# A layernorm loop with its statistics one tile less ahead, and attention scores woven in every 12 projection matmuls instead of every 15

## The chip, the cores and the metric

The kernel runs on the 8 cores of one Trainium2 chip, with the same program on each. Every core has half of one sequence: four sequences of 2048 tokens, 1024 query tokens per core. Nothing is exchanged between cores. The metric is the device time of the slowest core in microseconds (us), as the median of the runs.

## The reference

One transformer layer on x of shape [4, 2048, 2048], in float32:

```python
xn = layernorm(x)                          # no scale, no shift, eps 1e-5
q, k, v = xn @ Wq.T, xn @ Wk.T, xn @ Wv.T  # 16 heads of 128
attn = softmax(q @ k.T / sqrt(128)) @ v
ffn = xn @ W_base.T + b_base
e = argmax(xn @ router_W.T)                # one of 8 experts per token
ffn += 2.0 * ((xn @ A[e].T) @ Bw[e].T)     # rank 16
out = x + attn @ Wo.T + ffn
```

## The kernel before

The kernel is written engine by engine. A small class, `Prog`, records instructions in the order of the Python code, one list for each engine, and works out the semaphore waits from the names of the buffers that each instruction reads and writes. Each engine then runs its own list strictly in order. So where a line stands in the Python code decides its place on its engine.

**Opening (lines 262 to 344).** The 2048 tokens of the sequence are 16 tiles of 128 tokens x 2048 channels, 1 MB each. `ln_stats(tc)` issues the load of tile tc on SP's queue (L267), then four bn_stats (L271) and one bn_aggr (L275) on VectorE (DVE), then Ln and Exp on ScalarE (ACT; L277, L280) for the reciprocal standard deviation in `rcol`. `ln_norm(tc)` normalises the tile on DVE (L290), transposes it with 16 TensorE (PE) transposes (L298), and copies the result to `xnT` with two ACT copies (L302). It also holds the router's 16 small matmuls (L329), for tiles 0 to 7, and, in rounds 8 to 15, `mask_chain`: two short DVE instructions (L315, L317), a PE transpose (L320) and an ACT copy to `maskT` (L323). The loaded tiles go round four slots, two in `xst` and two in `pt`, which attention isn't using yet: tile tc lies in slot tc mod 4. The load of tile tc therefore waits for the norm of tile tc - 4, the last reader of the slot. The code runs the statistics of three tiles, and then in round tc the norm of tile tc followed by the statistics of tile tc + 3.

The first weight loads (L379, L381, L387: wq, wk, wv of head 0, converted from float32 to bfloat16 on the way, like `ats` and `wbls`) run on POOL's queue at the same time.

**Heads (lines 392 to 484 and 554 to 569).** `gen_proj(h)` is a generator of 170 steps: five rounds of 32 matmuls (L400, 128 x 512 outputs) with two DVE copies each (L410) that empty the two PSUM banks which the round has filled. The banks of the rounds come from three, numbered 0 (psB), 1 (psB) and 2 (the last quarter of psA):

| round | steps | result | banks, in order |
|---|---|---|---|
| 1 | 0 to 33 | qt | 0, 1 |
| 2 | 34 to 67 | kt, first half | 2, 0 |
| 3 | 68 to 101 | kt, second half | 1, 2 |
| 4 | 102 to 135 | vt, first half | 0, 1 |
| 5 | 136 to 169 | vt, second half | 2, 0 |

Within a round the matmuls alternate between its two banks, and the last two steps are the copies. `attn_s_weave` computes the scores of the head before, for one half of the queries: 16 score matmuls (L442) into psA banks 0 to 2, each followed by an Exp on ACT into `pt` (L448). It writes them in blocks of `blk` = 3 and takes `per` x `blk` steps from the generator after each block (the sixth block has one score). `attn_av` sums the 16 tiles of `pt` with a column of ones (L459), multiplies them with v (L471), and scales the result with the reciprocal sum (L464, L467, L476, L479, and L481 on DVE). `vtrans` transposes v with 16 PE transposes (L429) into psA banks 0 and 1 and copies each half with ACT (L433). For heads 1 to 15 the order is: weave, av, weave, the generator's rest, vtrans, av.

**End (lines 486 to 585).** The last head's attention is woven with the first output tiles; then come 14 more output tiles of 66 + 32 matmuls, with weights on POOL's queue and results and residuals on SP's.

Of the kernel before, what the change touches and what calls it, by code (L numbers as in the profile page):

```python
# [147 lines left out]
def build_program(debug=False):  # L148
# [27 lines left out]
    with ExitStack() as st:  # L176
# [48 lines left out]
        def psa(i):  # L225
            return psA[:, i * 512:(i + 1) * 512]
# [35 lines left out]
        def ln_stats(tc):  # L262
            if tc >= NTC:
                return
            sl = tc % 2
            xv, xk, ptk = xslots[tc % 4]
            p.emit("sync", lambda E, tc=tc, xv=xv: E.dma_start(  # L267
                xv, xtok[tc * 128:(tc + 1) * 128, :]), writes=[xk])
            s6 = st6[:, sl * 24:(sl + 1) * 24]
            for i in range(4):  # L270
                p.emit("dve", lambda E, xv=xv, i=i, s6=s6: E.bn_stats(  # L271
                    s6[:, i * 6:(i + 1) * 6], xv[:, i * 512:(i + 1) * 512]),
                    reads=[xk], writes=[f"st6{sl}"])
            s2 = st2[:, tc * 2:(tc + 1) * 2]
            p.emit("dve", lambda E, s6=s6, s2=s2: E.bn_aggr(s2, s6),  # L275
                   reads=[f"st6{sl}"], writes=[f"st2_{tc}"])
            p.emit("act", lambda E, s2=s2, sl=sl: E.activation(  # L277
                sqv[:, sl:sl + 1], s2[:, 1:2], AF.Ln, bias=epsc[:, 0:1],
                scale=1.0), reads=[f"st2_{tc}", "epsc"], writes=[f"sqv{sl}"])
            p.emit("act", lambda E, sl=sl, tc=tc: E.activation(  # L280
                rcol[:, tc:tc + 1], sqv[:, sl:sl + 1], AF.Exp, scale=-0.5),
                reads=[f"sqv{sl}"], writes=[f"rcol{tc}"])

        def ln_norm(tc):
            sl = tc % 2
            nxv, xk, ptk = xslots[tc % 4]
            xnv = xns[:, sl * D:(sl + 1) * D]
            xnk = f"xns{sl}"
            s2 = st2[:, tc * 2:(tc + 1) * 2]
            p.emit("dve", lambda E, nxv=nxv, xnv=xnv, s2=s2, tc=tc: E.tensor_scalar(  # L290
                xnv, nxv, s2[:, 0:1], rcol[:, tc:tc + 1],
                ALU.subtract, ALU.mult),
                reads=[xk, f"st2_{tc}", f"rcol{tc}"] + ptk, writes=[xnk])
            b0, b1 = (0, 1) if tc % 2 == 0 else (2, 3)
            for half, b in ((0, b0), (1, b1)):
                for j in range(8):
                    dc = half * 8 + j
                    p.emit("pe", lambda E, b=b, j=j, dc=dc, xnv=xnv: E.transpose(  # L298
                        psabf(b)[:, j * 128:(j + 1) * 128],
                        xnv[:, dc * 128:(dc + 1) * 128], idbf[:]),  # L300
                        reads=[xnk, "idbf"], writes=[f"psA{b}"])
                p.emit("act", lambda E, b=b, half=half, tc=tc: E.copy(  # L302
                    xnT3[:, half * 8:(half + 1) * 8, tc * 128:(tc + 1) * 128],
                    psabf(b).rearrange("p (a b) -> p a b", b=128)),
                    reads=[f"psA{b}"], writes=[f"xnT{tc}"])
            rtc = tc - 1
            if 0 <= rtc < 8:
                router(rtc)
            if tc >= 8:
                mask_chain(tc - 8)  # L310
# [26 lines left out]

        ln_stats(0)
        ln_stats(1)
        ln_stats(2)  # L340
        for tc in range(NTC):
            ln_norm(tc)
            ln_stats(tc + 3)

        def b2():
            for nb in range(2):
# [23 lines left out]
        def slot_bufs(h):  # L370
            sl = h % 2
            return (sl, qt[:, sl * QOWN:(sl + 1) * QOWN], f"qt{sl}",
                    kt[:, sl * SEQ:(sl + 1) * SEQ], f"kt{sl}",
                    vh[:, sl * SEQ:(sl + 1) * SEQ], f"vh{sl}")
# [17 lines left out]
        def gen_proj(h):  # L392
            sl, qtv, qtk, ktv, ktk, vhv, vhk = slot_bufs(h)

            def round2(ws, wkey, banks, nbs, dst, dkey):
                for dc in range(NDC):
                    for i, nb in enumerate(nbs):
                        ps_t, col, pk = PB[banks[i]]
                        p.emit("pe", lambda E, dc=dc, nb=nb, ps_t=ps_t,
                               col=col, ws=ws: E.matmul(  # L400
                            ps_t[:, col:col + 512],
                            ws[:, dc * 128:(dc + 1) * 128],
                            xnt(dc, nb * 512, (nb + 1) * 512),
                            start=(dc == 0), stop=(dc == NDC - 1)),
                            reads=[wkey] + XNALL, writes=[pk])
                        yield
                for i, nb in enumerate(nbs):
                    ps_t, col, pk = PB[banks[i]]
                    p.emit("dve", lambda E, nb=nb, ps_t=ps_t, col=col,
                           dst=dst: E.tensor_copy(  # L410
                        dst[:, nb * 512:(nb + 1) * 512],
                        ps_t[:, col:col + 512]),
                        reads=[pk], writes=[dkey])
                    yield

            yield from round2(wqs, "wqs", [0, 1], [0, 1], qtv, qtk)
            yield from round2(wks, "wks", [2, 0], [0, 1], ktv, ktk)
            yield from round2(wks, "wks", [1, 2], [2, 3], ktv, ktk)
            wdma_qk(h + 1)
            yield from round2(wvs, "wvs", [0, 1], [0, 1], vt, "vt0")  # L420
            yield from round2(wvs, "wvs", [2, 0], [2, 3], vt, "vt1")
            wdma_v(h + 1)

        def vtrans(h):
            sl, qtv, qtk, ktv, ktk, vhv, vhk = slot_bufs(h)
            for half in range(2):
                for jj in range(8):
                    kc = half * 8 + jj
                    p.emit("pe", lambda E, half=half, jj=jj, kc=kc: E.transpose(  # L429
                        psabf(half)[:, jj * 128:(jj + 1) * 128],  # L430
                        vt[:, kc * 128:(kc + 1) * 128], idbf[:]),
                        reads=[f"vt{half}", "idbf"], writes=[f"psA{half}"])
                p.emit("act", lambda E, half=half, vhv=vhv: E.copy(  # L433
                    vhv[:, half * 1024:(half + 1) * 1024], psabf(half)),
                    reads=[f"psA{half}"], writes=[vhk])

        def attn_s_weave(h, qb, pgen, per, nbanks, blk=4):
            sl, qtv, qtk, ktv, ktk, vhv, vhk = slot_bufs(h)
            for kc0 in range(0, NTC, blk):
                for kc in range(kc0, min(kc0 + blk, NTC)):  # L440
                    bk = kc % nbanks
                    p.emit("pe", lambda E, kc=kc, qb=qb, bk=bk, ktv=ktv, qtv=qtv: E.matmul(  # L442
                        psa(bk),
                        ktv[:, kc * 128:(kc + 1) * 128],
                        qtv[:, qb * 512:(qb + 1) * 512],
                        start=True, stop=True),
                        reads=[ktk, qtk], writes=[f"psA{bk}"])
                    p.emit("act", lambda E, kc=kc, bk=bk: E.activation(  # L448
                        pt[:, kc * 512:(kc + 1) * 512], psa(bk),
                        AF.Exp, scale=SCALE),  # L450
                        reads=[f"psA{bk}"], writes=[f"pt{kc}"])
                if pgen is not None:
                    for _ in range(per * blk):
                        next(pgen, None)
# [101 lines left out]
        pg = gen_proj(0)  # L556
# [3 lines left out]
        vtrans(0)  # L560
        for h in range(1, NH):
            pg = gen_proj(h)
            attn_s_weave(h - 1, 0, pg, 5, 3, blk=3)
            attn_av(h - 1, 0)
            attn_s_weave(h - 1, 1, pg, 5, 3, blk=3)
            for _ in pg:
                pass
            vtrans(h)
            attn_av(h - 1, 1)
# [40 lines left out]
def _get_nc(debug=False):  # L610
    if debug not in _NC_CACHE:
        _NC_CACHE[debug] = build_program(debug)
    return _NC_CACHE[debug]
# [52 lines left out]
```

How the kernel before makes its waits and increments, by code:

```python
            def body(E, items=items, eng=eng):  # L133
                for it in items:
                    if it[0] == "w":
                        E.wait_ge(sem[it[1]], waitval(it[1], it[2]))
                    else:
                        instr = it[1](E)
                        sname = it[2]
                        if (sname, it[3]) in tgt:
                            instr.then_inc(
                                sem[sname],
                                16 if sname in self.dma_sems else 1)
```

## Time and profile before

| | us |
|---|---|
| median of 2 runs | 1341.87 |
| lowest, highest | 1341.84, 1341.9 |
| profiled execution, own time | 1342.77 |
| its span on the slowest core (core 3) | 1341.2 |
| spans of the 8 cores | 1331.1 to 1341.2 |
| PE busy on that core | 1209.5 |
| ACT, DVE busy | 403.1, 225.5 |

The profile is of one execution, read on the core that took longest. A matmul of 128 x 512 shows as about 380 ns from start to end, but they are pipelined: one starts about every 216 ns. So start times, not durations, give PE's pace. In an answer of the timeline the first number is the start in us from the span's beginning, the second the length in us, "x16" the number of instructions merged, and the bracket the idle time before it with what ended it.

### The profile page before, as it was taken

How to read it: one execution, taken by the hardware profiler on the slowest of the kernel's cores; microseconds unless marked ns; L12 is line 12 of the kernel's file. 1: busy time of each engine (PE TensorE's matmuls, PEld its weight loads, DVE VectorE, ACT ScalarE, POOL GpSimd, SP SyncE). 2: the span in 40 equal slices, each digit the busy share in tenths (PEclk: the TensorE clock that was granted, in tenths of full speed). 3: DMA queues.
4: the chain of work that ended last, by engine and by line, in shares of the span. 5: the costliest groups of instructions: out<-in, count | busy, mean ns of one | idle time of the engine just before them, and what ended most of it. 6: DMA issues, size and time to landing. Idle time of an engine off the chain costs nothing.

```text
span 1341.2 us, 15282 instructions; the slowest of 8 cores (1331.1 to 1341.2 us)
## 1 busy us (share of the span) xinstructions
PE 1209.5 (90%) x5866; PEld 537.4 (40%) x5866; DVE 225.5 (17%) x326; ACT 403.1 (30%) x723; POOL 45.2 (3%) x89
## 2 busy tenths in 40 slices
PE   1338899999999999999999999999999997999998
PEld 1334334444444444444444444344444433444443
DVE  4782111111111111111111111111111100001001
ACT  2341134343333434343333334343333450000000
POOL 1000000000000000000000000000000000000000
PEclk9998999999999999999999999999999998999999
DMA  9651111110110111110111101110111204565664
GB/s 222 192 184 32 32 30 19 31 32 16 32 32 16 32 19 30 32 32 16 32 28 21 32 16 32 32 32 16 32 18 30 47 1 84 119 159 131 157 153 110
DMA packets 19255, 77.61 MB, mean 58 GB/s; under 512 B 2544, under 2 KB 2544, under 8 KB 17136
## 3 DMA queue, kind: packets, MB, share of 16 engines
q0 software_dynamic: 12128, 43.06, 19.4%
q1 hardware_dynamic: 7056, 33.57, 7.1%
q8 instruction: 49, 0.80, 0.2%
q14 instruction: 22, 0.18, 0.0%
HBM read 111.29 MB, written 8.39 MB: 89 GB/s over the span
## 4 chain that ended last, share of the span: by engine, by line
PE 85%; DVE 7%; DMA 5%; issue 2%; ACT 0%; DVEq 0%; SPq 0%; POOL 0%; ACTq 0%; POOLq 0%
PE psB L400 28%; PE psA L400 12%; PE psA L442 9%; PE psC L471 8%; PE psE L459 8%; PE psB L536 4%; PE psB L513 4%; PE psA L513 4%; PE psA L536 4%; DMA pt<-xtok 3%; DVE vt L410 2%; DMA xst<-xtok 2%; DVE st L271 2%; DVE kt L410 2%; DVE qt L410 1%
## 5 line engine op out<-in xcount | busy, mean ns | idle before, releaser
L448 ACT ACTIVATE pt<-psA 128x512 bf16<-128x512 f32 x512 | 271.8, 599 | 353.8 <-PE psA L442 353.4
L400 PE MATMUL psB<-xnT,wvs 128*128 128x512 bf16 x768 | 217.5, 379 | 8.7 <-DVE kt L410 8.2
L400 PE MATMUL psA<-xnT,wks 128*128 128x512 bf16 x512 | 193.9, 379 | 8.2 <-DVE kt L410 8.2
L400 PE MATMUL psB<-xnT,wks 128*128 128x512 bf16 x512 | 191.3, 379 | 8.2 <-DVE qt L410 8.2
L442 PE MATMUL psA<-qt,kt 128*128 128x512 bf16 x512 | 143.6, 380 | 3.0 <-ACT vh L433 1.6
L400 PE MATMUL psB<-xnT,wqs 128*128 128x512 bf16 x512 | 120.8, 385 | 1.7 <-ACT maskT L323 1.7
L400 PEld LDWEIGHTS psB<-xnT,wvs 128*128 128x128 bf16 x768 | 73.9, 98 | 106.5 <-issue 21.5
L471 PE MATMUL psC<-pt,vh 128*128 128x512 bf16 x512 | 116.1, 380 | 0.0
L459 PE MATMUL psE<-pt,onesc 128*1 128x512 bf16 x512 | 115.7, 379 | 0.0
L400 PE MATMUL psA<-xnT,wvs 128*128 128x512 bf16 x256 | 97.0, 379 | 0.0
L298 PE MATMUL psA<-idbf,xns 128*128 128x128 bf16 x256 | 28.9, 302 | 72.7 <-DVE xns L290 52.9
L481 DVE TENSOR_TENSOR ctall<-psC,bc 128x512 bf16<-128x512 f32 x32 | 22.1, 692 | 360.0 <-PE psA L442 313.2
L400 PEld LDWEIGHTS psB<-xnT,wks 128*128 128x128 bf16 x512 | 49.9, 98 | 72.3 <-issue 15.6
L400 PEld LDWEIGHTS psA<-xnT,wks 128*128 128x128 bf16 x512 | 49.9, 98 | 72.3 <-issue 15.6
L400 PEld LDWEIGHTS psB<-xnT,wqs 128*128 128x128 bf16 x512 | 50.7, 99 | 64.1 <-issue 5.5
L471 PEld LDWEIGHTS psC<-pt,vh 128*128 128x128 bf16 x512 | 47.5, 98 | 66.9 <-issue 14.0
L442 PEld LDWEIGHTS psA<-qt,kt 128*128 128x128 bf16 x512 | 47.5, 98 | 65.2 <-issue 13.7
L459 PEld LDWEIGHTS psE<-pt,onesc 128*1 128x1 bf16 x512 | 40.3, 84 | 67.5 <-issue 6.8
L513 PE MATMUL psB<-xnT,wks 128*128 128x512 bf16 x256 | 58.8, 385 | 5.6 <-DMA wks<-wb 5.6
L464 ACT ACTIVATE lnl<-psE 1x512 f32<-1x512 f32 x32 | 18.8, 587 | 136.7 <-PE psE L459 136.7
L536 PE MATMUL psB<-ctall,wqs 128*128 128x512 bf16 x256 | 58.2, 387 | 1.8 <-DVE ctall L481 1.8
L513 PE MATMUL psA<-xnT,vt 128*128 128x512 bf16 x256 | 57.4, 379 | 0.0
(68 smaller groups left out, 664.0 us busy)
## 6 DMA issues: line engine op xcount, KB each, us to landing
xst<-xtok SPq DMA_DIRECT2D x8, 1024.0 KB, 6.7
pt<-xtok SPq DMA_DIRECT2D x8, 1024.0 KB, 6.4
wqs<-wq POOLq DMA_DIRECT2D x16, 512.0 KB, 5.2
wks<-wk POOLq DMA_DIRECT2D x16, 512.0 KB, 5.2
wvs<-wv POOLq DMA_DIRECT2D x16, 512.0 KB, 5.2
xst<-xT SPq DMA_DIRECT2D x16, 512.0 KB, 10.1
outT<-outb SPq DMA_DIRECT2D x16, 512.0 KB, 9.5
wqs<-wo POOLq DMA_DIRECT2D x8, 512.0 KB, 6.4
```

The source lines that it names most:

```text
L271: p.emit("dve", lambda E, xv=xv, i=i, s6=s6: E.bn_stats(s6[:, i * 6:(i + 1) * 6], xv[:, i * 512:(i + 1) * 512]), reads=[xk], writes=[f"st6 ...
L298: p.emit("pe", lambda E, b=b, j=j, dc=dc, xnv=xnv: E.transpose(psabf(b)[:, j * 128:(j + 1) * 128], xnv[:, dc * 128:(dc + 1) * 128], idbf[: ...
L400: col=col, ws=ws: E.matmul(ps_t[:, col:col + 512], ws[:, dc * 128:(dc + 1) * 128], xnt(dc, nb * 512, (nb + 1) * 512), start=(dc == 0), sto ...
L410: dst=dst: E.tensor_copy(dst[:, nb * 512:(nb + 1) * 512], ps_t[:, col:col + 512]),
L442: p.emit("pe", lambda E, kc=kc, qb=qb, bk=bk, ktv=ktv, qtv=qtv: E.matmul(psa(bk), ktv[:, kc * 128:(kc + 1) * 128], qtv[:, qb * 512:(qb + 1 ...
L448: p.emit("act", lambda E, kc=kc, bk=bk: E.activation(pt[:, kc * 512:(kc + 1) * 512], psa(bk), AF.Exp, scale=SCALE), reads=[f"psA{bk}"], wr ...
L459: p.emit("pe", lambda E, kc=kc: E.matmul(psE[0:1, :], onesc[:], pt[:, kc * 512:(kc + 1) * 512], start=(kc == 0), stop=(kc == NTC - 1)), re ...
L464: p.emit("act", lambda E: E.activation(lnl[:], psE[0:1, :], AF.Ln), reads=["psE"], writes=["lnl"])
L471: p.emit("pe", lambda E, kc=kc, vhv=vhv: E.matmul(psC[:], vhv[:, kc * 128:(kc + 1) * 128], pt[:, kc * 512:(kc + 1) * 512], start=(kc == 0) ...
L481: p.emit("dve", lambda E, h=h, qb=qb: E.tensor_tensor(ctall[:, h * QOWN + qb * 512: h * QOWN + (qb + 1) * 512], psC[:], bc[:], ALU.mult), ...
L513: wbv=wbv, wbk_keys=wbk_keys, pk=pk: E.matmul(ps_t[:, off + nb * 512: off + (nb + 1) * 512], wbv[:, dc * 128:(dc + 1) * 128], xnt(dc, nb * ...
L536: p.emit("pe", lambda E, dc=dc, nb=nb, ps_t=ps_t, off=off, wot=wot: E.matmul(ps_t[:, off + nb * 512: off + (nb + 1) * 512], wot[:, dc * 12 ...
```

## The change

Two edits of numbers, nothing else. The first takes one statistics call from before the loop and lets the loop call `ln_stats` for tile tc + 2 instead of tc + 3. The second sets `per` from 5 to 4 in both weaves of heads 1 to 15: 12 steps of the generator follow a block of three scores instead of 15, 72 steps a weave instead of 90. What the generator has left runs between the second weave and `vtrans`: 26 steps, where before nothing was left.

```diff
         ln_stats(0)
         ln_stats(1)
-        ln_stats(2)
         for tc in range(NTC):
             ln_norm(tc)
-            ln_stats(tc + 3)
+            ln_stats(tc + 2)
...
         for h in range(1, NH):
             pg = gen_proj(h)
-            attn_s_weave(h - 1, 0, pg, 5, 3, blk=3)
+            attn_s_weave(h - 1, 0, pg, 4, 3, blk=3)
             attn_av(h - 1, 0)
-            attn_s_weave(h - 1, 1, pg, 5, 3, blk=3)
+            attn_s_weave(h - 1, 1, pg, 4, 3, blk=3)
             for _ in pg:
                 pass
             vtrans(h)
```

The first place is VectorE at the program's start. Before, three tiles' statistics stand ahead of the first norm (L290; `xst` and `pt` are the slots that a tile lies in):

```order
L271 BN_STATS st<-xst 128x6 x4
L275 BN_AGGR st<-st 128x2
L271 BN_STATS st<-xst 128x6 x4
L275 BN_AGGR st<-st 128x2
L271 BN_STATS st<-pt 128x6 x4
L275 BN_AGGR st<-st 128x2
L290 TENSOR_SCALAR xns<-xst,st,rcol 128x2048
L271 BN_STATS st<-pt 128x6 x4
L275 BN_AGGR st<-st 128x2
L290 TENSOR_SCALAR xns<-xst,st,rcol 128x2048
```

After the change two stand ahead of it:

```order
L271 BN_STATS st<-xst 128x6 x4
L275 BN_AGGR st<-st 128x2
L271 BN_STATS st<-xst 128x6 x4
L275 BN_AGGR st<-st 128x2
L290 TENSOR_SCALAR xns<-xst,st,rcol 128x2048
L271 BN_STATS st<-pt 128x6 x4
L275 BN_AGGR st<-st 128x2
L290 TENSOR_SCALAR xns<-xst,st,rcol 128x2048
L271 BN_STATS st<-pt 128x6 x4
L275 BN_AGGR st<-st 128x2
```

Every norm has moved ahead of one tile's five statistics instructions. The loads stand in the same order on SP's queue as before, and wait for the same norms.

The second place is TensorE between rounds 4 and 5 of the projection (`wvs` is the weight of v; psA in a row of `wvs` is bank 2, psB banks 0 and 1). Before, a block of three scores stands exactly at the boundary:

```order
L442 MATMUL psA<-qt,kt 128x512 [waits sem_act] x3
L400 MATMUL psB<-xnT,wvs 128x512 x15
L442 MATMUL psA<-qt,kt 128x512 [waits sem_act] x3
L400 MATMUL psB<-xnT,wvs 128x512 x14
L442 MATMUL psA<-qt,kt 128x512 [waits sem_act] x3
L400 MATMUL psA<-xnT,wvs 128x512 [waits sem_dve]
L400 MATMUL psB<-xnT,wvs 128x512 [waits sem_dve]
L400 MATMUL psA<-xnT,wvs 128x512
```

After the change the last score stands two matmuls ahead of the boundary (lines are one less than before):

```order
L441 MATMUL psA<-qt,kt 128x512 [waits sem_act] x3
L399 MATMUL psB<-xnT,wvs 128x512 x12
L441 MATMUL psA<-qt,kt 128x512 [waits sem_act] x3
L399 MATMUL psB<-xnT,wvs 128x512 x12
L441 MATMUL psA<-qt,kt 128x512 [waits sem_act]
L399 MATMUL psB<-xnT,wvs 128x512 x2
L399 MATMUL psA<-xnT,wvs 128x512 [waits sem_dve]
L399 MATMUL psB<-xnT,wvs 128x512 [waits sem_dve]
L399 MATMUL psA<-xnT,wvs 128x512
```

Nothing stands any more between the last matmuls of round 4 and the first two of round 5, which wait for VectorE.

The third place is TensorE at `vtrans` (L429). Before, the last score stands three matmuls ahead of it:

```order
L400 MATMUL psB<-xnT,wvs 128x512
L400 MATMUL psA<-xnT,wvs 128x512
L442 MATMUL psA<-qt,kt 128x512 [waits sem_act]
L400 MATMUL psB<-xnT,wvs 128x512
L400 MATMUL psA<-xnT,wvs 128x512
L400 MATMUL psB<-xnT,wvs 128x512
L429 MATMUL psA<-idbf,vt 128x128 [waits sem_act,sem_dve]
L429 MATMUL psA<-idbf,vt 128x128 x7
L429 MATMUL psA<-idbf,vt 128x128 [waits sem_dve]
```

After the change only matmuls of round 5 stand there:

```order
L399 MATMUL psA<-xnT,wvs 128x512
L399 MATMUL psB<-xnT,wvs 128x512
L399 MATMUL psA<-xnT,wvs 128x512
L399 MATMUL psB<-xnT,wvs 128x512
L428 MATMUL psA<-idbf,vt 128x128 [waits sem_act,sem_dve]
L428 MATMUL psA<-idbf,vt 128x128 x7
L428 MATMUL psA<-idbf,vt 128x128 [waits sem_dve]
```

The transposes still wait for ACT and DVE, but the last Exp lies 34 matmuls back instead of three.

## Rows read from the trace of the kernel before

**Rows 1.** The page: span and chain by engine, then slices of the clock.

```profile
span 1341.2 us, 15282 instructions; the slowest of 8 cores (1331.1 to 1341.2 us)
...
PEclk9998999999999999999999999999999998999999
...
PE 85%; DVE 7%; DMA 5%; issue 2%; ACT 0%; DVEq 0%; SPq 0%; POOL 0%; ACTq 0%; POOLq 0%
```

**Rows 2.** Chain of waits, opening: start us, length us, what.

```profile
30.45 10.71 DMA xst<-xtok
...
46.03 6.25 DMA pt<-xtok
...
57.15 6.28 DMA xst<-xtok
```

**Rows 3.** Timeline of the opening: VectorE's tiles, their loads, ScalarE.

```profile
8.45 3.08 DVE L271 BATCH_NORM_STATS2 st<-xst 128x6 f32<-128x512 f32 x4 [7.04 <-DMA xst<-xtok]
...
16.45 0.26 DVE L275 BATCH_NORM_AGGREGATE st<-st 128x2 f32<-128x24 f32 x1
...
23.62 7.15 SPq L267 DMA_DIRECT2D xst<-xtok  x2
...
25.73 3.08 DVE L271 BATCH_NORM_STATS2 st<-pt 128x6 f32<-128x512 f32 x4 [2.19 <-DMA pt<-xtok]
...
35.35 3.09 DVE L271 BATCH_NORM_STATS2 st<-xst 128x6 f32<-128x512 f32 x4 [4.98 <-DMA xst<-xtok]
...
41.25 3.08 DVE L271 BATCH_NORM_STATS2 st<-xst 128x6 f32<-128x512 f32 x4 [1.18 <-DMA xst<-xtok]
...
44.62 1.34 DVE L290 TENSOR_SCALAR xns<-pt,st,rcol 128x2048 bf16<-128x2048 f32 x1
...
47.20 2.17 ACT L302 COPY xnT<-psA 128x1024 bf16<-128x1024 bf16 x2 [1.82 <-PE psA L298]
```

**Rows 4.** Stretches of the opening: busy us (count), clock, DMA share, GB/s.

```profile
26.00:35.00 9.00, 2.27 (x32) 2.22 (x32) 3.96 (x6) 3.55 (x6) 0.00 (x0) 1.00 1.05 233
...
52.30:63.50 11.20, 4.38 (x66) 4.26 (x64) 8.59 (x12) 5.18 (x10) 0.00 (x0) 1.00 0.55 187
```

**Rows 5.** Timeline, end of the opening: VectorE, ScalarE, first projection.

```profile
91.33 3.08 DVE L271 BATCH_NORM_STATS2 st<-pt 128x6 f32<-128x512 f32 x4
...
96.35 3.08 DVE L271 BATCH_NORM_STATS2 st<-pt 128x6 f32<-128x512 f32 x4
...
103.45 1.34 DVE L290 TENSOR_SCALAR xns<-pt,st,rcol 128x2048 bf16<-128x2048 f32 x1
...
109.07 9.85 PE L400 MATMUL psB<-xnT,wqs 128*128 128x512 bf16 x32 [1.75 <-ACT maskT L323]
```

**Rows 6.** Timeline, TensorE in head 2: three round boundaries, then vtrans.

```profile
232.32 0.38 PE L400 MATMUL psA<-xnT,wks 128*128 128x512 bf16 x1
233.21 0.38 PE L400 MATMUL psB<-xnT,wks 128*128 128x512 bf16 x1 [0.51 <-DVE qt L410]
...
266.04 0.81 PE L442 MATMUL psA<-qt,kt 128*128 128x512 bf16 x3
266.69 0.38 PE L400 MATMUL psA<-xnT,wvs 128*128 128x512 bf16 x1
266.93 0.38 PE L400 MATMUL psB<-xnT,wvs 128*128 128x512 bf16 x1
...
274.26 0.38 PE L400 MATMUL psB<-xnT,wvs 128*128 128x512 bf16 x1
274.94 0.61 PE L429 MATMUL psA<-idbf,vt 128*128 128x128 bf16 x8 [0.30 <-ACT pt L448]
276.23 0.61 PE L429 MATMUL psA<-idbf,vt 128*128 128x128 bf16 x8 [0.68 <-DVE vt L410]
```

**Rows 7.** Timeline of the same head: VectorE's last copy of v.

```profile
275.40 0.69 DVE L410 CAST vt<-psB 128x512 bf16<-128x512 f32 x1 [0.17 <-DVE vt L410]
```

**Rows 8.** Timeline of the same head: ScalarE, three Exps of a block.

```profile
258.96 1.57 ACT L448 ACTIVATE pt<-psA 128x512 bf16<-128x512 f32 x3 [2.39 <-PE psA L442]
```

## The prediction

> **What bounds the kernel now.** I read the page first. The chain that ended last is 85% TensorE (PE), 7% VectorE (DVE) and 5% DMA [rows 1]. The DMA and DVE part is nearly all in the opening; after it PE is the bound. So the first edit has to be judged by the opening's DVE and loads, the second by PE's start times within a head.
>
> The opening, from the chain of waits: a load of a tile, then statistics, then a norm, then the next load. The loads on the chain take 10.71, 6.25 and 6.28 us [rows 2]. They start at 30.45, 46.03 and 57.15, that is every second tile. The reason stands in the order of DVE. The load of tile t waits for the norm of tile t-4; the norm of t-2 stands behind the statistics of t. So load, statistics and one norm are a loop that yields two tiles: 57.15 - 46.03 = 11.1 us, 5.6 us a tile. DVE itself needs less: 44.62 - 41.25 = 3.37 from statistics to norm, plus 1.34, about 4.75 us a tile with the gap, and 96.35 - 91.33 = 5.02 us in the rounds with the mask [rows 3, 5]. In the first 41 us another thing rules: the DMA engines are full (share 1.05) with tiles and the five converted weights, and after it they are half idle (0.55) [rows 4].
>
> In the heads PE starts a 128 x 512 matmul every 0.215 us. It stops where a round's second matmul needs the bank that DVE has only just begun to empty: 232.32 to 233.21, 0.89 us from start to start, a loss of 0.67 [rows 6]. One boundary has no such loss, that of rounds 4 and 5: three scores (266.04 to 266.69) run while DVE copies, and the next two matmuls start 0.24 apart [rows 6].
>
> **Edit 1, the statistics one tile less ahead.** No instruction is added or removed. Now the norm of t-1 stands behind the statistics of t, and the norm of t-3 ahead of the statistics of t-1. The loop of load, statistics and norm yields three tiles instead of two: 11.1 / 3 = 3.7 us a tile, less than DVE's own 4.75. After the DMA engines come free, DVE is the bound and its waits for tiles go. Its next-late thing is ScalarE (ACT): Ln and Exp of tile t+1 now stand behind the two copies of tile t-1. Those end 47.20 + 2.17 = 49.4, that is 3.4 us after the norm that they follow (44.62 + 1.34 = 46.0) [rows 3]; the statistics of t+1 take as long, and the norm that needs them comes a whole DVE tile later. So this costs nothing. Were that cover gone, it would cost the length of Ln and Exp, under 1 us a tile.
>
> The first 41 us need a choice. Norm 0 can start once the statistics of tile 1 are done, 16.45 + 0.26 = 16.7, so it ends and load 4 is issued at 18.2 instead of 23.62 [rows 3]; loads 5 and 6 follow in the same way, some us earlier each. What does an earlier issue bring on full DMA engines? Call s6 the start of tile 6's statistics.
>
> - At worst nothing: tiles 4 and 5 land as before, statistics at 35.35 and 41.25, then s6 = 41.25 + 4.75 = 46.0.
> - At best tiles keep the spacing of tiles 0 to 3, (25.73 - 8.45) / 3 = 5.76 us: s6 = 25.73 + 3 x 5.76 = 43.0.
> - I take the middle, 44.5. Tile 4 took 9.6 us after tile 3 though it had been issued at 23.62, before tile 3's statistics at 25.73 [rows 3], so part of that is sharing with the weights, part that SP's queue held only one load.
>
> From s6 on: three tiles at 4.75 to s9, six at 5.02 to s15: 44.5 + 14.25 + 30.1 = 88.9. The norms of tiles 14 and 15 are then left (before: 13, 14, 15); norm 15 starts 5.02 later, at 93.9. From norm 15 to the first projection it was 109.07 - 103.45 = 5.62 [rows 5], so the projection starts at 99.5. Gain 109.1 - 99.5 = 9.6 us, between 8.1 (s6 at 46.0) and 11.1 (s6 at 43.0).
>
> The Trainium skill ("DMA: Bandwidth & Descriptors", section Queues, rings and completion order) says that each DMA engine takes the queues that have work for it in turn, a packet at a time. By that rule a deeper SP queue gets no larger share while POOL's has work, which is the worst case above: 8.1 us and not 9.6. The full share of 1.05 agrees with a contest; no row here tells the two queues' shares apart.
>
> **Edit 2, 12 steps instead of 15.** What it moves is where scores and boundaries meet. Boundaries of rounds are at steps 34, 68, 102, 136. Scores stood at steps 0, 15, 30, 45, 60, 75 and 90, 105, 120, 135, 150, 165; step 135 is between the two copies of round 4. Now they stand at 0, 12, 24, 36, 48, 60 and 72, 84, 96, 108, 120, 132. None is at a boundary: after the score at 132 come two matmuls, then the boundary bare. Rounds 4 and 5 use the same banks in the same order as rounds 1 and 2 (0, 1, then 2, 0), so the price is that boundary's: 0.67, less the 0.02 that is lost there already. 0.65 x 15 heads = 9.8 us. Bounds: 0 if something else covers the copy, 0.68 x 15 = 10.2 by the largest such wait in the head. The other three boundaries were bare and stay so: score 36 is two matmuls late for the one at 34.
>
> At vtrans PE now waits 0.30 for the last Exp, 274.26 to 274.94 [rows 6]. That Exp is now 34 matmuls old and the wait goes. But the second half of the transposes waits for DVE's last copy, which ends at 275.40 + 0.69 = 276.09, and starts at 276.23 [rows 6, 7]. That copy follows the last matmul as before, so an earlier first half only waits longer: gain 0, at most 15 x 0.30 = 4.5. Exps: three take 1.57 us [rows 8], a block of 12 + 3 matmuls 15 x 0.215 = 3.2, so ACT still hides; with the copy of the sums ahead of them there is still about 1 us.
>
> **Sum.** -9.6 + 9.8 = +0.2 us. The profiled execution took 1342.77 (span 1341.2), so 1343.0; it stands 0.9 above the median of 1341.87, so about 1342. A measurement of this kernel can tell about 2% (27 us) from no change; both terms are far below.
>
> **Rivals.**
>
> - Tiles land no earlier (the worst case above): gain 8.1, net +1.7, 1343.6. For it: DMA share 1.05. Against: SP's queue held one load for part of that time.
> - Tiles come at full spacing: gain 11.1, net -1.3, 1340.6; with some of the 4.5 us at vtrans, 1338.
> - The opening hardly moves, because eight cores loading at 1 MB per 4.75 us (220 GB/s each) slow each other. Loads then stay at 5.3 us a tile; gain about 3, net +7, 1349. Against: the stretch of rows 4 moved 233 GB/s a core with conversions beside them.
> - The bare boundary costs nothing, the second edit doesn't do what I say: 1342 - 9.8 = 1332. Against: the boundary of rounds 1 and 2, same banks, 0.67.
> - Slower: the clock. Each head now has four short stops of PE before vtrans instead of three. If the fourth made the granted clock fall once a head, a round of 32 matmuls would take 9.85 us, as at 109.07 [rows 5], instead of 32 x 0.215 = 6.9: 15 x 2.9 = 44 us, 1386, 3.3% slower. It decides from the point where the clock row leaves 9 in the middle slices; before, all slices between the fifth and the thirtieth show 9 with three such stops a head [rows 1], full speed. I give it little. The Trainium skill ("TensorE: Matmul & The Clock Gate", section A second HAM failure mode: psum-queue depth-cycling) speaks against this change: frequent short idle times of PE between groups that cycle through PSUM banks make the clock swing between its levels. By that rule the time would be the 1386 of this rival; the trace, at 9 with 45 such stops, doesn't agree so far.
>
> **How the numbers follow.** Forecast as summed, 52%; tiles no earlier 19%; full spacing 14%; opening hardly moves 7%; boundary free 5%; clock 3%. Predicted 1342.0. Beyond the terms there is the slowest core of eight: spans differ by 10 us (1331.1 to 1341.2) [rows 1], and where the clock falls at the start of the projections and at waits for weights at the end shifts by chance, some 2 us each way. The opening's jitter between cores should shrink, since DVE's pace is the same on all. The range 1337.5 to 1346 holds the first three cases with that scatter and leaves the last three, 15%, and tails out. Faster by over 2% needs 27 us, which no case gives: 0.01. Slower by over 2% is the clock rival alone, 0.03. The rest 0.96.
>
> **What would show it.** Right: the first projection starts near 99.5 instead of 109.07; DVE waits for tiles only before about 45 us; load 4 is issued near 18; statistics start 4.75 and later 5.02 apart; PE waits for DVE's vt copy at L399 15 times, about 0.5 us each by the waits; a head takes 0.65 us more; the wait of L428 for the Exp is gone, with the second half's wait for DVE unchanged or longer. Wrong: waits of DVE for tiles after 50 us; a gap-free boundary at round 5; clock below 9 in the middle; a head longer by more than 0.7 us.

## The result, and the profile after

The changed kernel took 1342.99 us (median of 27 runs) against 1340.8 for the kernel before in the same series (26 runs). The ratio is 1.0014, with a 95% interval of 1.0008 to 1.0021, that is 1.1 to 2.8 us slower. In some executions one half of the cores runs slower; the ratios leave these executions out, the medians count them in. The forecast of 1342.0, with a net of +0.2 us, was nearly no change; the truth is a small loss inside the stated range. As forecast, two terms of some 8 and 10 us nearly cancel.

The page of the kernel after, the rows that answer to [rows 1]:

```profile
span 1341.0 us, 15281 instructions; the slowest of 8 cores (1335.0 to 1341.0 us)
...
PEclk9999999999999999999999999999999998999999
...
PE 85%; DVE 8%; DMA 3%; issue 2%; ACT 0%; DVEq 0%; SPq 0%; POOL 0%; ACTq 0%; POOLq 0%
```

DMA's part of the chain fell from 5% to 3% and DVE's rose from 7% to 8%. The clock stays at 9 in the middle slices; from 200 to 1000 us its mean is 1.00 in both kernels.

The timeline of the opening, the rows that answer to [rows 3] and [rows 5] (core 7):

```profile
16.60 1.28 DVE L290 TENSOR_SCALAR xns<-xst,st,rcol 128x2048 bf16<-128x2048 f32 x1
...
17.96 5.88 SPq L267 DMA_DIRECT2D xst<-xtok  x2
...
25.38 3.09 DVE L271 BATCH_NORM_STATS2 st<-pt 128x6 f32<-128x512 f32 x4 [1.94 <-DMA pt<-xtok]
...
31.81 3.08 DVE L271 BATCH_NORM_STATS2 st<-xst 128x6 f32<-128x512 f32 x4 [1.72 <-DMA xst<-xtok]
...
37.65 3.09 DVE L271 BATCH_NORM_STATS2 st<-xst 128x6 f32<-128x512 f32 x4 [1.13 <-DMA xst<-xtok]
...
43.75 3.08 DVE L271 BATCH_NORM_STATS2 st<-pt 128x6 f32<-128x512 f32 x4 [1.40 <-DMA pt<-xtok]
...
48.38 3.08 DVE L271 BATCH_NORM_STATS2 st<-pt 128x6 f32<-128x512 f32 x4
...
52.99 3.08 DVE L271 BATCH_NORM_STATS2 st<-xst 128x6 f32<-128x512 f32 x4
...
88.16 3.08 DVE L271 BATCH_NORM_STATS2 st<-pt 128x6 f32<-128x512 f32 x4
```

The reader is to see three things. Load 4 goes out at 17.96 instead of 23.62. Tiles 4, 5 and 6 start their statistics at 31.81, 37.65 and 43.75, still with a bracket that names a DMA. From tile 7 on the bracket is empty: tiles 7 and 8 follow at VectorE's (DVE's) pace, 4.6 us apart, and the last tile's statistics start at 88.16 instead of 96.35. The first projection starts at 98.67 on this core (the forecast said 99.5).

That is one core. Over all eight, the first projection started at 105.5 to 109.5 before, mean 107.6, and at 98.7 to 99.8 after, mean 99.4. So the cores also come closer together, and the mean gain is 8.2 us, not the 10.4 between the two cores whose rows are shown.

The other term, the waits of TensorE in the heads of the kernel after (from 170 to 1055 us: who waited for whom, us in total, times, longest):

```profile
PE psA L428 <- DVE vt L409: 16.0, 14, 1.1
...
PE psB L399 <- DVE qt L409: 7.2, 14, 0.5
PE psB L399 <- DVE vt L409: 7.2, 14, 0.5
```

and the boundary of rounds 4 and 5 in its timeline, which answers to [rows 6]:

```profile
257.27 0.38 PE L441 MATMUL psA<-qt,kt 128*128 128x512 bf16 x1
257.49 0.59 PE L399 MATMUL psB<-xnT,wvs 128*128 128x512 bf16 x2
...
257.92 0.38 PE L399 MATMUL psA<-xnT,wvs 128*128 128x512 bf16 x1
...
258.81 0.38 PE L399 MATMUL psB<-xnT,wvs 128*128 128x512 bf16 x1 [0.51 <-DVE vt L409]
```

257.92 to 258.81 is 0.89 us from start to start, the very number of the boundary of rounds 1 and 2 in [rows 6]. Before, the pair stood 0.24 apart. The window of the waits leaves out head 1; from 110 us to 1065, all heads, the row for `vt` at the projection's line counts 16 waits after the change and one before it (head 0 has no scores to cover it). So 15 are new.

The distance from one head's first copy of q to the next one's, before and after:

```profile
232.37 0.69 DVE L410 CAST qt<-psB 128x512 bf16<-128x512 f32 x1 [7.30 <-PE psB L400]
...
293.11 0.69 DVE L410 CAST qt<-psB 128x512 bf16<-128x512 f32 x1 [7.30 <-PE psB L400]
```

```profile
222.75 0.69 DVE L409 CAST qt<-psB 128x512 bf16<-128x512 f32 x1 [7.31 <-PE psB L399]
...
284.13 0.69 DVE L409 CAST qt<-psB 128x512 bf16<-128x512 f32 x1 [7.31 <-PE psB L399]
```

A head took 60.74 us (and does so in e1, below) and takes 61.38. 0.64 x 15 heads = 9.6 us.

### The profile page after: what moved, and what is told of

Same layout as the page of the kernel before. It is cut to its first block, busy times and chain, and to the rows that moved or that the text cites. A ratio compares the mean times of both kernels' runs of the same rounds, so it can differ in the third digit from the quotient of the medians.

```text
span 1341.0 us, 15281 instructions; the slowest of 8 cores (1335.0 to 1341.0 us)
## 1 busy us (share of the span) xinstructions
PE 1210.7 (90%) x5866; PEld 540.4 (40%) x5866; DVE 224.9 (17%) x326; ACT 403.2 (30%) x723; POOL 45.2 (3%) x89
## 4 chain that ended last, share of the span: by engine, by line
PE 85%; DVE 8%; DMA 3%; issue 2%; ACT 0%; DVEq 0%; SPq 0%; POOL 0%; ACTq 0%; POOLq 0%
PE psB L399 28%; PE psA L399 12%; PE psA L441 9%; PE psC L470 8%; PE psE L458 8%; PE psB L512 4%; PE psB L535 4%; PE psA L512 4%; PE psA L535 4%; DMA pt<-xtok 3%; DVE vt L409 3%; DVE st L271 2%; DVE kt L409 2%; DVE xns L290 1%; DVE qt L409 1%
## 5 line engine op out<-in xcount | busy, mean ns | idle before, releaser
L399 PEld LDWEIGHTS psA<-xnT,wks 128*128 128x128 bf16 x512 | 50.0, 98 | 74.0 <-issue 15.6
L399 PEld LDWEIGHTS psB<-xnT,wks 128*128 128x128 bf16 x512 | 50.0, 98 | 72.3 <-issue 15.6
L432 ACT COPY vh<-psA 128x1024 bf16<-128x1024 bf16 x32 | 32.4, 1012 | 136.8 <-PE psA L428 136.7
```

The costliest lines, as they stand in the source:

```text
L399: col=col, ws=ws: E.matmul(ps_t[:, col:col + 512], ws[:, dc * 128:(dc + 1) * 128], xnt(dc, nb * 512, (nb + 1) * 512), start=(dc == 0), sto ...
L432: p.emit("act", lambda E, half=half, vhv=vhv: E.copy(vhv[:, half * 1024:(half + 1) * 1024], psabf(half)), reads=[f"psA{half}"], writes=[vhk])
```

## The experiments

Each is compared with the kernel before, run in the same series (e1 to e4 are one series, e5 to e8 another, e9 and e10 a third); differences between experiments of one series are read directly, others through the ratios. "Opening" is the start of the first projection, mean of the eight cores of the profiled execution.

| run | median us | ratio to before, interval | opening |
|---|---|---|---|
| changed kernel | 1342.99 | 1.0014 (1.0008 to 1.0021) | 99.4 |
| e1, edit 1 alone | 1332.07 | 0.994 (0.9927 to 0.9953) | 98.8 |
| e2, edit 2 alone | 1349.71 | 1.008 (1.0067 to 1.0093) | 105.6 |
| e3, one boundary covered | 1331.84 | 0.9939 (0.9925 to 0.9954) | 98.1 |
| e4, all boundaries covered | 1301.54 | 0.9717 (0.9704 to 0.9731) | 98.5 |
| e5, weights held back | 1340.44 | 1.0011 (1.0002 to 1.0021) | 97.2 |
| e6, statistics one tile ahead | 1350.47 | 1.0087 (1.0073 to 1.0101) | 106.4 |
| e7, e4 and vtrans moved | 1283.19 | 0.9583 (0.9569 to 0.9597) | 98.0 |
| e8, e7 and e5 | 1282.11 | 0.9576 (0.9562 to 0.959) | 96.8 |
| e9, weights spread | 1335.22 | 0.9969 (0.9959 to 0.998) | 91.9 |
| e10, e7 and e9 | 1277.52 | 0.9536 (0.9523 to 0.9548) | 91.9 |

### e1 and e2: each edit alone

e1 is the change's first hunk alone, e2 its second.

> Edit 1 alone: statistics one tile less ahead, weaves at 15 steps as before. My theory (two separate terms, each on the path): the first projection starts about 8 us earlier on the mean core (99.4 instead of 107.6), heads take 60.74 us as before, so about 8 us faster than before, ratio 0.994. Rival (the opening's gain is lost again later on, at the clock or at the weights of the end): less than 4 us.

> Edit 2 alone: weaves at 12 steps, statistics three tiles ahead as before. Theory: each of 15 heads 0.65 us longer, 9.6 to 9.8 us in all, ratio 1.007; opening unchanged. Rival (the stall is a part of something that the opening's shift decides): less than 6 us or more than 13.

Measured: e1 0.994, 8.0 us faster (interval 6.3 to 9.8); e2 1.008, 10.7 us slower (9.0 to 12.5). Both rivals' numbers are missed: the terms are separate and each has its full size. Their product, 1.002, is the changed kernel's 1.0014 within the intervals. The mean of the eight cores tells the same in two parts. From the first projection to the end it takes 1228.7 us before, 1228.4 in e1, 1239.0 in e2 and 1239.6 in the changed kernel, so edit 1 changes the opening alone and edit 2 what follows it alone. (That is 10.4 to 10.9 for edit 2, some 1 us more than the 9.6 read at the boundary; where it lies no row here tells.) The waits of TensorE (PE) in e2 between 200 and 1060 us show where its time went, and those of e1 between 170 and 1050 what is not there:

```profile
PE psA L429 <- DVE vt L410: 16.0, 14, 1.1
PE psB L400 <- DVE vt L410: 7.2, 14, 0.5
```

```profile
PE psA L428 <- DVE vt L409: 9.6, 14, 0.7
...
PE psA L428 <- ACT pt L447: 4.2, 14, 0.3
```

The second row of e2 is the new one; e1's waits have none for `vt` at the projection's line. (The 16.0 of the first row, where e1 has 9.6 and 4.2, is no loss: see "Edit 2" below.) In the execution of e2 that was profiled, the old opening ended at 105.6, 2 us earlier than in the kernel before. The old opening waited for memory at 13 of its 16 tiles in the profiled execution of the kernel before, and scatters from one execution to the next. Against e1's 98.8, edit 1 would be worth 6.9 and not 8.8.

### e3: cover given back to one boundary

In the changed kernel, the second weave takes a list of (scores, steps) so that three scores stand at step 135:

```diff
-            attn_s_weave(h - 1, 1, pg, 4, 3, blk=3)
+            attn_s_plan(h - 1, 1, pg, [(3, 12), (3, 12), (3, 12), (3, 12), (1, 15), (3, 9)])
```

(The definition of `attn_s_plan` is left out here and below.)

> The changed kernel, with only the second weave's blocks moved so that three scores stand at step 135, between rounds 4 and 5 (blocks at 72, 84, 96, 108, 120 with one score, 135 with three). Theory (it is the cover at that boundary and nothing else of the 12-step pace): 9.6 us faster than the changed kernel, heads back at 60.74, so as fast as edit 1 alone, about 8 us faster than before. Rival (the shorter blocks, or the 26 steps without a score, cost the time): no gain over the changed kernel.

Measured: 1331.84, against 1332.07 of e1 in the same series. The blocks of 12 steps and the 26 steps without scores are still there, and cost nothing; the wait of 16.0 us at vtrans is still there as well. The whole loss of edit 2 is which matmuls stand at one boundary.

### e4: cover at all four boundaries

```diff
-            attn_s_weave(h - 1, 0, pg, 4, 3, blk=3)
+            attn_s_plan(h - 1, 0, pg, [(3, 11), (3, 11), (3, 12), (3, 17), (1, 17), (3, 17)])
...
-            attn_s_weave(h - 1, 1, pg, 4, 3, blk=3)
+            attn_s_plan(h - 1, 1, pg, [(3, 17), (3, 11), (3, 11), (1, 12), (3, 17), (3, 17)])
```

> The changed kernel with three scores at each of the four boundaries, steps 34, 68, 102 and 136 (other blocks at 0, 22, 11, 51, 85, 113, 124, 153). Theory: every boundary's 0.65 us goes, 4 x 0.65 x 15 = 39 us faster than the changed kernel, about 1304 us, ratio to before 0.972, heads of 58.8 us. Rival (a stop of PE is only shifted, to the Exps of the scores or to the next user of the bank): heads stay above 60 us. Rival (DVE's second copy still makes PE wait after three scores, since two copies take 1.4 us): a part is left at each boundary, 0.1 to 0.3 us.

(The blocks at 51 and 124 have one score, the others three.) Measured: 1301.54 and 0.9717. Against e3, which lacks three of the four covers, it is some 30 us, 0.67 a boundary and head; against the changed kernel's ratio 40 us. A head takes 58.79 us (220.42 to 279.21 between the first copies of q). The waits of PE between 170 and 1050 us:

```profile
PE psA L428 <- DVE vt L409: 17.1, 15, 1.1
PE psA L441 <- ACT pt L447: 0.6, 1, 0.6
```

All waits at the projection's line are gone, so three scores cover one copy fully and nothing is left for the second rival. What remains is the wait before the second half of v's transposes.

### e5: the converted loads held back

```diff
+        p.emit("pool", lambda E: E.dma_start(
+            wqs[:], wq4[0].rearrange("p a b -> p (a b)")),
+            reads=["rcol6"], writes=["wqs"])
...
```

(wks, wvs, ats and wbls follow it on POOL's queue; their issues at the program's start are taken out.)

> The changed kernel with its five converted loads (wqs, wks, wvs, ats, wbls) held back until tile 6's statistics are done. It asks what the first 44 us cost. Theory: tiles wait there only because these loads share the DMA engines; alone, DVE's pace rules from tile 1, tile 6's statistics start at about 33.5 instead of 43.8, and the first projection at about 89 instead of 99: 10 us faster than the changed kernel. Rival (the held loads collide with tiles 8 to 12 instead and make DVE wait there, as it has only some 3 us in hand a tile): less than half of it, waits of DVE after 45 us. Rival (eight cores' tiles alone fill the memory): tiles 0 to 3 still land over 4 us apart.

Measured: 1340.44, ratio 1.0011; the opening ended 2.1 us earlier than in the changed kernel, not 10, and next to nothing of it reached the time. The rival of the collision is right. Its timeline (core 5):

```profile
36.60 3.08 DVE L268 BATCH_NORM_STATS2 st<-pt 128x6 f32<-128x512 f32 x4
...
41.50 0.53 POOL L550 DMA_DIRECT2D wqs<-wq  x1 [38.22 <-ACT rcol L277]
...
60.08 3.08 DVE L268 BATCH_NORM_STATS2 st<-pt 128x6 f32<-128x512 f32 x4 [3.80 <-DMA pt<-xtok]
...
72.47 3.08 DVE L268 BATCH_NORM_STATS2 st<-xst 128x6 f32<-128x512 f32 x4 [1.81 <-DMA xst<-xtok]
```

Tile 6 starts at 36.60, 7 us earlier than with the loads at the start, though 3 us later than the theory's 33.5: DVE's own pace, 4.6 us a tile, rules from tile 2 on, which started at 18.21. So the first half of the theory holds, and the rival of the eight cores is wrong: after tile 1 (1.02 us) DVE waits for no tile until the loads go out. Then five converted loads go out together, and DVE waits for tiles again, once for 3.80 us. From 45 to 80 us the DMA share of this core is 0.98 to 1.05.

### e6: statistics one tile ahead

```diff
         ln_stats(0)
-        ln_stats(1)
         for tc in range(NTC):
             ln_norm(tc)
-            ln_stats(tc + 2)
+            ln_stats(tc + 1)
```

> The changed kernel with the statistics only one tile ahead (tile tc + 1 in round tc). Theory: each norm now stands right behind its own tile's statistics and waits for ScalarE's Ln and Exp, 0.8 to 1 us a tile, about 13 us slower than the changed kernel over 15 tiles, DVE waiting for ACT at L290. Rival (the loads of the next tile have the loss covered, while tiles are late anyway): 3 us or less.

Measured: 1.0087, that is 7 thousandths above the changed kernel's ratio, about 10 us; the opening ends 7.0 us later. Both numbers lie between theory (13) and rival (3). DVE's waits in its opening:

```profile
DVE xns L290 <- ACT rcol L280: 15.6, 16, 2.2
DVE st L271 <- DMA xst<-xtok: 7.5, 1, 7.5
```

The wait for Ln and Exp is there as priced, 15.6 us over 16 tiles, 0.93 each for tiles 2 to 9 and 0.86 after them. But DVE's waits for tiles, 11.2 + 4.3 = 15.5 us in the changed kernel, fell to 7.5, that of the very first tile. The two share the same time while tiles are late anyway: +15.6 - 8.0 = +7.6. (The other 3 us of the time are not explained: in the profiled executions the mean core takes 1346.0 us against 1338.9, the opening's 7 us and no more.) So two tiles ahead is the depth that this loop wants: three leave it waiting for memory, one waits for ACT.

### e7 and e8: the transposes inside the attention

e7 calls `vtrans(h)` from within `attn_av(h - 1, 1)`, after the sums (L459) and before the product with v (L471), instead of ahead of it; e8 adds e5.

> e4 with vtrans moved into the last attn_av of a head, between the 16 sums and the 16 matmuls with v, so that 3.5 us of PE work lie between round 5 and the transposes. Theory: the wait for DVE's last copy before the second half of the transposes (1.14 us by the waits of PE, 15 times, 17.1 us) goes: 17 to 18 us faster than e4, about 1284 us. Rival (the two ACT copies of v then delay the reciprocal of the sums or the next head's Exps): a new wait of PE on ACT at L475 or the scores, gain under 10 us.

> e7 with the loads held back as in e5. Theory: the two gains add, since one lies in the opening and the other in the heads: about 1274 us, 10 us less than e7, ratio to before 0.95. Rival: the opening's gain is lost at the start of the projections (clock, or weights not there).

Measured: e7 1283.19, 18.4 us less than e4's 1301.54 (in another series; by the ratios, 18 us). The row for L428 in e4's waits is gone, and between 170 and 1040 us one row is left in all heads:

```profile
PE psA L441 <- ACT pt L447: 0.6, 1, 0.6
```

(Lines below the new code are shifted; this wait belongs to the last head.) A head takes 57.48 us. e8 misses its forecast of 1274: it is 1.1 us less than e7, as little as e5 had already shown for its part. Its rival is missed too, since the opening itself ended only 1.2 us earlier than e7's (96.8 against 98.0), so there was no gain to lose later.

### e9 and e10: the converted loads spread

The five loads wait for `rcol` of tiles 1 (ats), 4 (wqs), 7 (wks), 10 (wvs) and 13 (wbls); their issues at the program's start are taken out.

```diff
+        p.emit("pool", lambda E: E.dma_start(
+            ats[:], atd[:].rearrange("p a b -> p (a b)")),
+            reads=["rcol1"], writes=["ats"])
+        p.emit("pool", lambda E: E.dma_start(
+            wqs[:], wq4[0].rearrange("p a b -> p (a b)")),
+            reads=["rcol4"], writes=["wqs"])
...
```

> The changed kernel with its five converted loads spread over the opening: ats behind tile 1's statistics, wqs behind tile 4's, wks 7, wvs 10, wbls 13. e5 showed that all five at once make tiles late wherever they stand. Theory (it is the burst: one load at a time fits in the DMA engines' idle share beside one tile per 4.75 us): DVE waits for tiles only before tile 1, the first projection starts at about 91 to 92 instead of 99, some 7 us faster than the changed kernel. Rival (the loads' total is what counts, so that each of them costs about the same 2 us wherever it stands): first projection at 96 or later, as in e5, gain 2 us or less.

> The same spread in e7 (all boundaries covered, vtrans inside attn_av). Theory: the opening's gain adds to the heads', about 7 us below e7's 1283: 1276. Rival: the loads' total counts, 1281 or more, as e8.

Measured: e9's opening ends at 91.9, 7.4 us earlier than the changed kernel's and 15.7 earlier than before; the time is 0.9969, 6 us below the changed kernel by the ratios. DVE's waits for tiles (core 4):

```profile
DVE st L268 <- DMA xst<-xtok: 8.4, 2, 8.2
DVE st L268 <- DMA pt<-xtok: 2.3, 1, 2.3
```

8.2 us of it is the wait for the very first tile; waits of 0.2 and 2.3 are left of all others (0.7 to 3.5 us in all on the eight cores). So it was the burst of conversions, not their total. e10 beats both kernels: 1277.52, ratio 0.9536, 4.6% faster than before, 5.7 us below e7, 6.3 by the ratios, where the theory said 7.

## Why the prediction was right, point by point

**What bounds the kernel.** Right: e1 and e2 change one stage each, and each shows in full in the time.

**Edit 1, the loop of three tiles.** Right. After tile 6 DVE no longer waits for tiles (0.24 us on one core is all that is left on the eight), and tiles stand 4.6 to 5.0 us apart, once 5.4. That ACT's Ln and Exp would be hidden is right: no row of DVE waiting for `rcol` stands among the changed kernel's. The price if the cover were gone, "under 1 us a tile", is what e6 measured, 0.86 to 0.93.

**Edit 1, the choice in the full DMA engines.** The middle, 44.5 for tile 6, was close: 43.75, nearer to the best end (43.0) than to the worst (46.0). Tiles kept 6.1 us of spacing ((43.75 - 25.38) / 3). Where it came from can be read from a stretch of both kernels, 19 to 41 us, before first and after second (busy us, clock, DMA share, GB/s):

```profile
19.00:41.00 22.00, 4.92 (x56) 4.66 (x57) 12.66 (x18) 5.61 (x11) 0.00 (x0) 1.00 0.95 219
```

```profile
19.00:41.00 22.00, 7.70 (x105) 7.26 (x102) 15.56 (x23) 9.80 (x17) 0.00 (x0) 1.00 1.03 248
```

Before, the engines were not quite full, 0.95 over these 22 us against 1.03, and moved 219 GB/s against 248. And the tiles took something from the weights as well: the last of them, wvs, landed 41.2 us after its issue instead of 36.1. What the Trainium skill says of taking turns ("DMA: Bandwidth & Descriptors", Queues, rings and completion order) had given the worst end, 46.0. The trace doesn't bear that out: tile 4, issued 5.7 us earlier, started 3.5 us earlier. For 14 of these 22 us before, SP's queue held a single load (only tile 3 until 23.6, only tile 4 from 25.6 to 30.5, only tile 5 from 35.3 to 40.2); after the change it always held two. How the turns are taken no run here tells.

**Edit 1, the gain.** Here is the step that was mis-sized: "109.1 - 99.5 = 9.6 us". The 99.5 was right (98.7 to 99.8 on the eight cores). The 109.1 was not a fair start: it is the opening of one core, the slowest but one, in one execution. The mean over cores was 107.6 in that same trace, and 105.6 in the execution of e2. By the mean, edit 1 gains 8.2 (107.6 to 99.4), or 6.9 from e2 to e1; e1 measured 8.0. The slowest core of a program isn't always the one whose opening ended last: what follows took 1225.6 to 1232.1 us on the eight cores before, so the gain of the core that is slowest in the opening is not the gain of the time.

**Edit 2.** Right in place and nearly in size: 0.65 x 15 = 9.8 forecast, 0.64 x 15 = 9.6 read, 10.7 (9.0 to 12.5) measured by e2; e3 shows that this boundary is all of it. At vtrans: the wait for the Exp went, as said, and the wait for DVE's copy grew by as much as the first half moved forward. The first half starts right behind the last matmul, 0.22 after it instead of 0.68, and the second half waits 1.15 instead of 0.68, so 16.0 for 14 heads instead of 9.5. (The 0.30 that the row gives for the Exp is counted from the end of the matmul before, so it is less than the 0.46 by which the start moved.) The timeline of the changed kernel, same head as above:

```profile
265.50 0.61 PE L428 MATMUL psA<-idbf,vt 128*128 128x128 bf16 x8
...
267.25 0.61 PE L428 MATMUL psA<-idbf,vt 128*128 128x128 bf16 x8 [1.15 <-DVE vt L409]
```

The last matmul starts one pace of 0.215 ahead of the first row, at 265.28, and the second half 1.97 later. Before, it was 276.23 - 274.26 = 1.97 [rows 6] as well. This is the row that looks like a loss in the waits and is none; only the heads' length tells.

**The sum.** -8.2 + 9.6 = +1.4, or -6.9 + 9.6 = +2.7; measured +1.9. e1 and e2 together give -8.0 + 10.7 = +2.7. The forecast's +0.2 is low mostly because the opening's term, 9.6, was 1.4 to 2.7 us too large. The nearness of 1342.0 to 1342.99 is in part luck: the forecast was worked out from a median of 1341.87 for the kernel before, which was 1340.8 in this series. The forecast also said that a measurement could tell about 2% from no change; with 26 and 27 runs it told 0.14%.

**Rivals.** Tiles no earlier: wrong, tile 4 was 3.5 us earlier. Opening hardly moves: wrong. Boundary free: wrong (e2, e3). Full spacing: half true, and the 4.5 us at vtrans that it might have added did not come (e3 is as fast as e1). The clock: no stop of 0.67 us brought it down; the granted clock is full in the middle (1.00 from 200 to 1000 us) with 60 such stops as with 45. Removing them all (e4, 1.00) didn't raise it either: the 0.67 a boundary is the whole gain. What the Trainium skill says of short idle times between groups ("TensorE: Matmul & The Clock Gate", A second HAM failure mode: psum-queue depth-cycling) is not borne out in this kernel: 60 stops, clock at 9.

What is open: e5's opening ended 2.1 us earlier than the changed kernel's, but only some 0.4 us of it show in the ratios, whose intervals are about 1 us wide each way. In the profiled executions it was not lost later: from the first projection to the end the mean core took 1238.9 us against 1239.6, and its whole span was 2.8 us shorter. The slowest core, which the time goes by, was only 0.4 us faster (1340.6 against 1341.0). Whether that is scatter of the slowest of eight, no run here tells.

## What to carry to other kernels

Where work of one kind is woven into another, ask first what stands at the places where the receiving stream must stop anyway. The pace of the weave (12 or 15) cost nothing here; the place of four blocks of three matmuls was worth 40 us, twenty times what the change moved on balance. When two terms cancel, read each as a mean over cores and executions, not on the slowest core: here the openings of one execution spread over 4.0 us before and over 1.2 after, and those of two executions of the same opening lay 2 us apart. And a prefetch one tile further ahead in program order can be less far ahead in time: count which instruction the slot's release stands behind.

## What the runs showed of the hardware that was not expected

- Five converted loads of 1 MB (float32 read, bfloat16 written), issued together, keep the DMA engines full, beside the tiles, for more than 30 us wherever they stand: a share of 0.98 to 1.08 from 4 to 36 us in the kernel before, 0.98 to 1.05 from 45 to 80 in e5. (At the start the tiles do so alone too: with the weights held back, e5 has 0.97 to 1.02 from 5 to 15 us.) Spread one by one over the opening, on the core shown they cost waits of 2.5 us in all (e9).
- Tiles alone land fast enough for DVE from the third on: with the weights held back, tile 1's statistics started at 13.65 and tile 6's at 36.60, 4.6 us apart, at DMA shares of 0.55 to 0.68 from 15 to 40 us.
- The opening that waits for memory ended between 105.5 and 109.5 on the eight cores of one execution; the one of the changed kernel, bound by DVE from tile 7 on, between 98.7 and 99.8. A shorter opening need not be more even: e9's ended between 89.6 and 94.0.
